# Row maxima from the high parts, a new order of the attention steps, and a flag made in pieces

## The chip, the cores and the metric

One core of a Trainium2 chip runs the whole layer in one launch. Times are device microseconds (us) of that core. TensorE (PE) multiplies, VectorE (DVE), ScalarE (ACT) and GpSimd (POOL) work on tiles in SBUF, and the first two of these three also on PE's results in PSUM; SyncE (SP) issues the DMAs. Each engine works through its own list in order and waits for the others by semaphores.

## The reference

B = 8 sequences of T = 1024 rows with C = 128 columns. R = 64 is the width of the latents.

```python
latent = hidden_states @ W_basis.T
v = hidden_states @ W_v.T + b_v
scores = einsum('bqr,bkr->bqk', latent, latent) * (1.0 / sqrt(R))   # causal mask, then softmax
out = (att @ v) @ W_o.T + b_o

x = x + layernorm(attention(layernorm(x)))
x = x + layernorm(ffn(layernorm(x)))     # ffn: silu(w1 x) * (w2 x), gelu(h1 .), gelu(h2 .), w3 . ; width 512
```

## The kernel before

The scores and the MLP need more than one pass at reduced precision, so values are split into a high part (rounded to float32r) and a low part (what is left), and products are made from the parts.

**Attention.** Sequence b goes through these stages. DVE takes the LN statistics (L626) and POOL the power -1/2 (rstd1, L326); ACT, and in sequence 0 partly DVE, normalise (L417, L645). PE transposes (L943), ACT copies (L423), PE makes the latents (L950) twice, one copy above the other on the 128 partitions. ACT rounds them to lat_hh (L428) and copies the upper 64 partitions to lat_hl (L429); DVE writes the low part into the lower 64 partitions of lat_hl (L669) and into lat_l1 (L672); both are lo_lat. POOL copies the high part to lat_hm (copy_hm, L336). A product of lat_hh with lat_hl is thus high times high plus high times low; the second product of a score (L988) is low times high, with one row more (lat_l1's row R and lat_hm's row R), through which the row maximum is subtracted.

The maxima come first: max_scores (L966) makes 12 products of the rows' tiles with all columns up to the diagonal, in two PSUM banks, DVE takes each one's maximum (take_max, L680 and L684), joins two halves (join_max, L690), PE transposes the maxima to one row (lay_max, L972), and ACT copies it, with the factor -1, to lat_hm's row R (copy_max_row, L451). Then 12 score pieces follow (L986, L988), each with an exp on ACT (L435); POOL zeroes the triangle of the eight diagonal pieces (causal, L345), PE makes the attended values (attend, L1004), ACT copies them (copy_yt, L440), PE projects (project, L1017) into ps_prep, ACT copies the result (copy_o, L446), DVE takes its statistics (post_stats, L697; post_variance, L704 to L712), POOL the power (rstd_post, L351), and DVE adds it to x (add_x1, L719).

**Order.** It is written out by hand, engine by engine. After a start for sequence 0, PE's step(b) for b = 0 to 6 lays scores and attends of sequence b between latents and maxima of sequence n = b + 1 and the transposes of sequence b + 2; ACT's loop, DVE's prep_step(b) and POOL's loop follow the same steps. The last part, `last = 7`, has no maxima to make.

**Weights.** In each step, as w_at says, ACT rounds two or one of the 11 pieces of the MLP's weights (hi_weights, L457) and POOL subtracts (lo_weights, L362; 128x512 each), in even steps two pieces and in odd steps one. In the last part DVE reduces all low parts to one maximum per partition (L891), PE sums them over the partitions (L1147), DVE makes a flag (L896), and PE loads it and chooses between the MLP with and without the low parts (here all are zero, and the shorter one runs). The MLP is a loop over 16 groups of 512 rows.

## Time and profile before

| | |
|---|---|
| median of 3 runs | 559.1 us (558.27 to 560.36) |
| the profiled execution | 557.5 us, its span 555.7 us |
| PE busy | 517.3 us, 93% |
| ACT, DVE, POOL busy | 417.2, 404.3, 131.9 us |
| granted PE clock, mean | 0.987 |

Durations and starts are those of the one profiled execution; its start is 0. A matmul's end is modelled, so two neighbours can overlap in the timeline, and PE's true pace is read from the starts. An fp32 matmul stands as two instructions (x2 for one product). "Idle before" is what the profile sees of a wait, with the engine, tile and line that ended it. A granted clock of 1.00 is 2.4 GHz and of 0.50 is 1.2 GHz.

### The profile page before, as it was taken

Reading aid. Unit: us, or ns where it says so; the run is one execution under the profiler, and the core shown is the slowest. Engines: PE = TensorE matmul, PEld = TensorE weight load, DVE = VectorE, ACT = ScalarE, POOL = GpSimd, SP = SyncE. Lnnn points to the kernel's source line nnn. Section 1 sums busy time; section 2 is a strip of 40 time slices with the busy share of each in tenths; the row PEclk is TensorE's granted clock in tenths of the full one; section 3 lists DMA queues with packets and bytes.
Section 4 is the critical chain, followed back from the end, with each engine's and each line's share of the span. In section 5 each row is a group of like instructions: output and inputs, shape, how many; then the busy total and the mean of one; then the engine's idle time right before and its main releaser. Section 6 shows DMA issues by size and latency. Waiting matters only on the chain.

```text
span 555.7 us, 7724 instructions
## 1 busy us (share of the span) xinstructions
PE 517.3 (93%) x2324; PEld 393.3 (71%) x2324; DVE 404.3 (73%) x1158; ACT 417.2 (75%) x729; POOL 131.9 (24%) x160
## 2 busy tenths in 40 slices
PE   4688998998998888999999999999999999999993
PEld 3356666666665556888888888888888888888782
DVE  4676687687686957687877877967967977876744
ACT  3467677767764469798898897897887887988862
POOL 5224443542543301011211211211201202102021
PEclk9899999999999999999999999999999999999997
DMA  6730000000000000000000000000000000000001
GB/s 171 246 109 1 1 1 0 1 2 0 1 1 1 1 2 2 0 1 19 19 0 19 19 0 19 19 0 19 3 16 19 0 19 19 0 19 19 0 20 38
DMA packets 19096, 11.75 MB, mean 21 GB/s; under 512 B 897, under 2 KB 17666, under 8 KB 19074
## 3 DMA queue, kind: packets, MB, share of 16 engines
q1 hardware_dynamic: 19074, 11.48, 6.9%
q8 instruction: 11, 0.18, 0.1%
q14 instruction: 11, 0.09, 0.1%
HBM read 7.28 MB, written 4.19 MB: 21 GB/s over the span
## 4 chain that ended last, share of the span: by engine, by line
PE 82%; DVE 8%; POOL 4%; ACT 3%; issue 2%; POOLq 0%; DVEq 0%; ACTq 0%
PE ps_h L1173 42%; PE ps_yt L1004 9%; PE ps_g L1173 5%; PE ps_y L1173 5%; PE ps_u L1173 5%; PE ps_prep L1017 3%; PE ps_prep L950 2%; PE ps_s L988 2%; PE ps_s L986 2%; PE ps_max L966 2%; POOL w_lo L362 2%; DVE row_max L684 1%; PE ps_max L972 1%; DVE max_junk L680 1%; PE ps_y L1223 1%
## 5 line engine op out<-in xcount | busy, mean ns | idle before, releaser
L1173 PE MATMUL ps_h<-h_hi,w_hi 128*128 128x512 f32 x512 | 204.7, 400 | 1.7 <-ACT h_full L542 1.1
L1173 PE MATMUL ps_h<-h_lo,w_hi 128*128 128x512 f32 x512 | 202.3, 395 | 0.0
L1173 PEld LDWEIGHTS ps_h<-h_hi,w_hi 128*128 128x128 f32 x512 | 96.2, 188 | 25.8 <-DVE h_lo L789 1.7
L1173 PEld LDWEIGHTS ps_h<-h_lo,w_hi 128*128 128x128 f32 x512 | 96.4, 188 | 22.0
L356 POOL TENSOR_TENSOR ln_rstd<-ln_var,minus_half 128x8 f32<-128x8 f32 (+1 forms) x19 | 27.9, 1466 | 245.3 <-DVE ln_var L250 245.3
L783 DVE SCALAR_TENSOR_TENSOR h_full<-ps_u,scales,gate 128x512 f32<-128x512 f32 x64 | 47.7, 748 | 48.9 <-ACT gate L531 48.9
L1004 PE MATMUL ps_yt<-probs,xa 128*128 128x512 f32 (+1 forms) x192 | 77.2, 502 | 3.2 <-POOL probs L345 3.2
L542 ACT ACTIVATE h_full<-ps_h,scales 128x512 f32<-128x512 f32 x64 | 44.0, 688 | 31.1 <-PE ps_h L1173 22.7
L435 ACT ACTIVATE probs<-ps_s 128x512 f32<-128x512 f32 (+1 forms) x96 | 45.2, 493 | 23.2 <-PE ps_s L988 22.5
L794 DVE TENSOR_TENSOR h_lo<-h_full,h_hi 128x512 fp32r<-128x512 f32 x64 | 44.0, 701 | 17.8 <-ACT h_hi L547 17.8
L799 DVE TENSOR_TENSOR h_lo<-h_full,h_hi 128x512 fp32r<-128x512 f32 x64 | 43.7, 685 | 16.9 <-ACT h_hi L558 16.9
L553 ACT ACTIVATE h_full<-ps_h,scales 128x512 f32<-128x512 f32 x64 | 44.2, 690 | 9.7 <-DVE h_lo L799 6.1
L966 PE MATMUL ps_max<-lat_hl,lat_hh 128*128 128x512 f32 (+2 forms) x96 | 44.8, 489 | 6.9 <-DVE lat_l L672 3.2
L531 ACT ACTIVATE gate<-ps_g,scales 128x512 f32<-128x512 f32 x64 | 44.2, 693 | 8.5 <-PE ps_g L1173 8.4
L986 PE MATMUL ps_s<-lat_hl,lat_hh 128*128 128x512 f32 (+1 forms) x96 | 46.0, 482 | 0.0
L789 DVE TENSOR_TENSOR h_lo<-h_full,h_hi 128x512 fp32r<-128x512 f32 x64 | 42.7, 686 | 3.7 <-ACT h_hi L536 3.5
L1004 PEld LDWEIGHTS ps_yt<-probs,xa 128*128 128x128 f32 x192 | 35.2, 196 | 13.8 <-issue 5.6
L547 ACT CAST h_hi<-h_full 128x512 fp32r<-128x512 f32 x64 | 39.5, 618 | 1.6
L558 ACT CAST h_hi<-h_full 128x512 fp32r<-128x512 f32 x64 | 39.6, 621 | 1.1
L684 DVE TENSOR_REDUCE row_max<-ps_max 128x1 f32<-128x512 f32 x32 | 22.1, 690 | 24.0 <-PE ps_max L966 24.0
L345 POOL TENSOR_SCALAR_AFFINE_SELECT probs<-probs 128x128 f32<-128x128 f32 x64 | 18.2, 298 | 83.8 <-ACT probs L435 83.2
L536 ACT CAST h_hi<-h_full 128x512 fp32r<-128x512 f32 x64 | 37.9, 616 | 0.2 <-DVE h_full L783 0.2
(111 smaller groups left out, 926.1 us busy)
## 6 DMA issues: line engine op xcount, KB each, us to landing
out_dram<-x_sb SPq DMA_DIRECT2D x16, 256.0 KB, 2.3
x_sb<-x_dram SPq DMA_DIRECT2D x7, 512.0 KB, 3.7
w_raw<-w_mlp_t_dram SPq DMA_DIRECT2D x1, 2816.0 KB, 12.1
x_sb<-x_dram SPq DMA_DIRECT2D x2, 256.0 KB, 3.0
w_basis<-w_basis_dup_t_dram SPq DMA_DIRECT2D x1, 64.0 KB, 2.9
w_v_sb<-w_v_dram SPq DMA_DIRECT2D x1, 64.0 KB
w_o_sb<-w_o_t_dram SPq DMA_DIRECT2D x1, 64.0 KB
w_vx<-b_v_dram SPq DMA_DIRECT2D x1, 0.5 KB
```

The lines of the kernel that those rows point to most:

```text
L435: act.activation(probs[:, at:at + end - q], ps_s[:, n % 2, 0:end - q], ACT.Exp, scale=SCALE).then_inc(probs_ready, 1)
L531: act.activation(gate[:, c % 2, :], ps_g[:, c % 2, :], ACT.Silu, scale=scales[:, 0, c:c + 1]).then_inc(gate_ready, 1)
L542: act.activation(h2_full[:, c % 2, :], ps_h[:, c % 2, :], ACT.Gelu, scale=scales[:, 2, c:c + 1]).then_inc(h2_act, 1)
L553: act.activation(h3_full[:, c % 2, :], ps_h[:, c % 2, :], ACT.Gelu, scale=scales[:, 3, c:c + 1]).then_inc(h3_act, 1)
L783: v.scalar_tensor_tensor(out=h1_full[:, c, :], in0=ps_u[:, c % 2, :], scalar=scales[:, 1, c:c + 1], in1=gate[:, c % 2, :], op0=ALU.mult, o ...
L789: v.tensor_tensor(h1_lo[:, c, :], h1_full[:, c, :], h1_hi[:, c, :].bitcast(F32), ALU.subtract).then_inc(h1_ready, 1)
L794: v.tensor_tensor(h2_lo[:, c, :], h2_full[:, c % 2, :], h2_hi[:, c, :].bitcast(F32), ALU.subtract).then_inc(h2_ready, 1)
L799: v.tensor_tensor(h3_lo[:, c, :], h3_full[:, c % 2, :], h3_hi[:, c, :].bitcast(F32), ALU.subtract).then_inc(h3_ready, 1)
L966: pe.matmul(ps_max[:, n % 2, 0:width], lat_hh[p][:, t * P:(t + 1) * P], lat_hl[p][:, k:k + width], start=True, stop=True).then_inc(max_sco ...
L986: pe.matmul(ps_s[:, n % 2, 0:end - q], lat_hh[p][:, k], lat_hl[p][:, q:end], start=True, stop=False)
L1004: ins = pe.matmul(ps_yt[:, h, q - h * BANK:end - h * BANK], xn[b % 3][:, j, :], probs[:, at:at + end - q], start=(j == 0), stop=stop)
L1173: ins = pe.matmul(bank, w[:, chunk, cols], h[:, k, :], start=(k == 0 and n == 0), stop=(k == len(weights) - 1 and n == len(passes) - 1))
```

## The change

The row maxima are made from lat_hh alone. Since lat_hh holds the high part twice, the product is twice the score of the high parts; the row of lat_l1 that multiplies the maximum becomes -0.5 instead of 1, and copy_max_row copies without a factor. max_scores waits for hh_ready only, and scores waits for the other parts. The lists of the engines are reordered: both latents of the next sequence stand at the head of a step, projections 2 and 3 of the sequence before go through the two banks of ps_max, LN statistics of sequence b + 3 stand at the end of a step on DVE, post_variance behind the first two maxima, lo_weights behind all triangles. The flag's reduce is made piece by piece: weigh_lo(b) reduces the pieces that step b made, in the step after, and at the end seven columns are reduced to one. Of the start, the memsets of lat_l1 follow the first two rstd1, sequence 0's second transposes precede its latents, and the statistics of sequence 1 precede its first maxima.

The core of the diff:

```diff
 POOL
-            st.then(pool.memset(lat_l1[0][R:R + 1, :].bitcast(F32), 1.0))
-            pool.memset(lat_l1[1][R:R + 1, :].bitcast(F32), 1.0).then_inc(consts_ready, 1)
-            pool.wait_ge(consts_ready, 1)
             rstd1(0, 0, x_cols)
             rstd1(0, 1, y_cols)
+            pool.wait_ge(ln1_rstd, 2)
+            st.then(pool.memset(lat_l1[0][R:R + 1, :].bitcast(F32), -0.5))
+            pool.memset(lat_l1[1][R:R + 1, :].bitcast(F32), -0.5).then_inc(consts_ready, 1)
+            pool.wait_ge(consts_ready, 1)
             copy_hm(0, 0)
+            rstd1(1)
             copy_hm(0, 1)
-            rstd1(1)
 ...
                 if b > 0:
                     causal(b, 0)
                     causal(b, 1)
+                    causal(b, 2)
+                    causal(b, 3)
-                if b + 2 < B:
+                if 0 < b < B - 2:
                     rstd1(b + 2)
                 elif b + 2 == B:
                     rstd_both(0)
-                if b > 0:
-                    causal(b, 2)
-                    causal(b, 3)
                 if b + 1 < B:
                     copy_hm(b + 1, 0)
                     copy_hm(b + 1, 1)
                 if b > 0:
                     rstd_post(b - 1)
+                if b == 0:
+                    rstd1(2)
                 causal(b, 4)
-                for k in w_at[b]:
-                    lo_weights(k)
                 causal(b, 5)
                 causal(b, 6)
                 causal(b, 7)
+                for k in w_at[b]:
+                    lo_weights(k)
 ACT
             normalise(0, range(0, 2), 0)
-            normalise(0, range(4, 6), 1)
+            normalise(0, range(4, 5), 1)
             copy_xt(0, 0)
+            copy_xt(0, 1)
             round_lat(0, 0)
-            copy_xt(0, 1)
             round_lat(0, 1)
 ...
+                if n < B:
+                    round_lat(n, 0)
                 if b > 0:
                     exp(b, 0)
                     exp(b, 1)
-                    copy_o(b - 1, 2, 0)
-                    copy_o(b - 1, 3, 1)
+                if n < B:
+                    round_lat(n, 1)
+                if b > 0:
+                    copy_o(b - 1, 2, ps_max[:, 0, :] if n < B else ps_prep[:, 0, :])
+                    copy_o(b - 1, 3, ps_max[:, 1, :] if n < B else ps_prep[:, 1, :])
                     exp(b, 2)
                     exp(b, 3)
-                if n < B:
-                    round_lat(n, 0)
                 exp(b, 4)
-                if n < B:
-                    round_lat(n, 1)
+                for k in w_at[b]:
+                    hi_weights(k)
+                copy_yt(b, 0)
                 exp(b, 5)
-                copy_yt(b, 0)
+                if 0 < b < B - 2:
+                    normalise(b + 2, range(0, 4))
 ...
 DVE
+            def weigh_lo(b):
+                v.wait_ge(w_lo_ready, w_at[b].stop)
+                return v.tensor_reduce(lo_parts[:, b:b + 1],
+                                       w_lo[:, w_at[b].start:w_at[b].stop].rearrange("p k n -> p (k n)").bitcast(U32),
+                                       AX_X, ALU.max)
             def prep_step(b):
                 n = b + 1
+                lo_lat(n, 0)
+                if b > 0:
+                    last = post_stats(b - 1, range(2, NG))
+                lo_lat(n, 1)
+                take_max(n, 0, 1)
+                if b == 0:
+                    ln1_variance(2, ln1_stats(2, 1))
+                elif b + 2 < B:
+                    ln1_scale(b + 2)
+                if b > 0:
+                    post_variance(b - 1, last)
+                take_max(n, 2, 3, 4)
+                if b == 0:
+                    ln1_scale(2)
+                take_max(n, 5, 6, 7, 8, 9, 10, 11)
+                join_max(n)
+                post_stats(b, range(0, 2))
+                if b > 0:
+                    weigh_lo(b - 1)
+                    add_x1(b - 1)
+                if b + 3 < B:
+                    ln1_stats(b + 3, 0)
+                    ln1_variance(b + 3, ln1_stats(b + 3, 1))
 ...
-            v.wait_ge(w_lo_ready, WK)
-            v.tensor_reduce(lo_max[:], w_lo[:].rearrange("p k n -> p (k n)").bitcast(U32),
-                            AX_X, ALU.max).then_inc(flag_step, 1)
+            st.then(weigh_lo(B - 2))
+            v.tensor_reduce(lo_max[:], lo_parts[:], AX_X, ALU.max).then_inc(flag_step, 1)
 DVE, the start
-            fold_values()
             ln1_scale(0, 1, y_cols)
-            normalise_first(1, range(6, 8))
-            lo_lat(0, 0)
-            take_max(0, 0, 1, 2, 3)
-            lo_lat(0, 1)
-            take_max(0, 4)
+            normalise_first(1, range(5, 8))
+            fold_values()
             ln1_stats(1, 0)
             ln1_variance(1, ln1_stats(1, 1))
-            take_max(0, 5, 6, 7)
-            centre_output()
+            take_max(0, 0, 1, 2, 3)
+            lo_lat(0, 0)
             ln1_scale(1)
+            take_max(0, 4, 5, 6, 7)
+            lo_lat(0, 1)
             take_max(0, 8, 9, 10, 11)
             join_max(0)
+            centre_output()
+            ln1_stats(2, 0)
 PE
                     pe.matmul(ps_max[:, n % 2, 0:width], lat_hh[p][:, t * P:(t + 1) * P],
-                              lat_hl[p][:, k:k + width], start=True, stop=True).then_inc(max_scores_done, 1)
+                              lat_hh[p][:, k:k + width], start=True, stop=True).then_inc(max_scores_done, 1)
```

PE's step(b) after the change, for b > 0 (S score, A attend, M maximum of the next sequence, P projection, T transposes): latents 0, 1; S0, S1; P2, P3 of b - 1 (into ps_max); S2, S3; A0, A1; S4; A2, A3; M0, M1; S5; M2; A4; M3; S6; M4; A5; M5; P0; S7; M6; A6; M7; P1; M8; S8; A7; M9; S9; M10; A8; S10; M11; S11; A9; T0 of b + 2; A10, A11; T1; lay_max. M0 and M1 wait until ACT has copied P2 and P3; M of number n from 2 on waits until DVE has taken n - 2. In step 0 everything of the sequence before falls away. At the start PE has both transposes of sequence 0, both latents, M0 to M4, lay_max of the first half, M5, S0, S1, and then the rest.

## Rows read from the trace of the kernel before

**Rows 1.** Busy time by stretch: start:end, length; PE, PEld, DVE, ACT, POOL; clock; DMA
```profile
22.75:29.60 6.85, 5.70 (x12) 3.61 (x13) 2.65 (x11) 3.60 (x10) 1.88 (x5) 0.50 0.51 153
92.07:113.19 21.12, 20.27 (x96) 13.99 (x97) 15.99 (x63) 15.25 (x35) 8.76 (x13) 1.00 0.00 1
113.19:134.90 21.71, 20.30 (x96) 14.08 (x97) 16.11 (x63) 15.77 (x36) 9.87 (x14) 1.00 0.01 2
156.01:177.71 21.70, 19.87 (x93) 13.56 (x94) 16.04 (x62) 12.49 (x27) 9.87 (x14) 1.00 0.01 1
177.71:196.57 18.86, 16.42 (x78) 10.88 (x79) 15.51 (x41) 9.10 (x21) 4.17 (x9) 1.00 0.00 1
```

**Rows 2.** Chain that ended last: start, us, what (end of step 0, begin of the MLP)
```profile
49.22 1.03 PE ps_max L972 x8
...
196.57 0.72 PE ps_g L1173 x2
```

**Rows 3.** Timeline of PE, step 4: start, us, line, tiles, count, idle before and releaser
```profile
132.17 0.91 PE L1004 MATMUL ps_yt<-probs,xa 128*128 128x384 f32 x2 [0.49 <-POOL probs L345]
...
134.90 1.03 PE L972 MATMUL ps_max<-ident,row_max 128*1 128x128 f32 x8 [0.92 <-DVE row_max L690]
```

**Rows 4.** Timelines of DVE, ACT and POOL in step 4, from 113 on
```profile
113.05 2.18 DVE L719 SCALAR_TENSOR_TENSOR x_sb<-o_sb,post_rstd,x_sb 128x128 f32<-128x128 f32 x8
115.16 1.64 DVE L626 BATCH_NORM_STATS2 bn<-x_sb 128x6 f32<-128x128 f32 x8
...
117.56 0.87 DVE L697 BATCH_NORM_STATS2 post_bn<-o_sb 128x6 f32<-128x128 f32 x4
...
120.56 0.33 DVE L704 TENSOR_TENSOR post_t<-post_bn 128x8 f32<-128x8 f32 x1
...
121.91 0.69 DVE L669 TENSOR_TENSOR lat_hl<-ps_prep,lat_hh 64x512 fp32r<-64x512 f32 x1 [0.30 <-ACT lat_hh L428]
...
123.22 0.27 DVE L680 CUSTOM_DVE_ANT_0 max_junk<-ps_max,mask_own 128x128 bf16<-128x128 f32 x1
...
116.85 0.82 ACT L446 COPY o_sb<-ps_prep 128x258 f32<-128x258 f32 x2
117.57 0.56 ACT L435 ACTIVATE probs<-ps_s 128x256 f32<-128x256 f32 x2
...
117.72 1.64 POOL L326 TENSOR_TENSOR ln_rstd<-ln_var,minus_half 128x8 f32<-128x8 f32 x1 [0.48 <-DVE ln_var L250]
...
119.82 1.03 POOL L336 TENSOR_TENSOR lat_hm<-lat_hh,ones 64x512 fp32r<-64x512 f32 x1
```

**Rows 5.** Groups by line, whole span: busy us, mean ns of one; idle before
```profile
L362 POOL TENSOR_TENSOR w_lo<-w_raw,w_hi 128x512 fp32r<-128x512 f32 x11 | 13.9, 1276 | 0.0
...
L891 DVE TENSOR_REDUCE lo_max<-w_lo 128x1 f32<-128x5632 uint32 x1 | 6.0, 6011 | 0.0
```

**Rows 6.** Timelines of POOL and DVE at the start, where they meet
```profile
4.43 0.94 POOL L319 MEMSET lat_l<- 1x1024 f32 x1
4.84 0.56 DVE L246 TENSOR_SCALAR ln_mean<-ln_mean 128x4 f32<-128x4 f32 x1
...
35.40 2.03 POOL L336 TENSOR_TENSOR lat_hm<-lat_hh,ones 64x512 fp32r<-64x512 f32 x2
35.47 0.99 DVE L639 SCALAR_TENSOR_TENSOR ln_bias<-ln_mean,ln_rstd 128x8 f32<-128x8 f32 x1 [0.33 <-POOL ln_rstd L326]
```

**Rows 7.** Timelines of ACT, DVE and PE at the start: exp, statistics, lay-out of sequence 0
```profile
19.26 0.98 ACT L435 ACTIVATE probs<-ps_s 128x512 f32<-128x512 f32 x2 [1.57 <-PE ps_s L988]
19.40 1.64 DVE L626 BATCH_NORM_STATS2 bn<-x_sb 128x6 f32<-128x128 f32 x8
...
31.36 0.60 PE L972 MATMUL ps_max<-ident,row_max 128*1 128x128 f32 x4 [0.55 <-DVE row_max L690]
```

**Rows 8.** Timeline of PE in the last stretch before the MLP
```profile
189.10 0.19 PE L1147 MATMUL ps_prep<-ones,lo_max 128*1 128x1 f32 x2 [1.24 <-DVE lo_max L891]
...
190.78 0.71 PE L1017 MATMUL ps_prep<-w_x,yt_sb 128*128 128x129 f32 x4 [0.46 <-DVE lo_flag L896]
```

More of the change, by code:

```diff
@@ L412, in _, with normalise @@
         def _(act):
-            def normalise(b, tiles, h=1):
+            def normalise(b, tiles, h=1, last=True):
                 act.wait_ge(ln1_ready, ln1_nth(b, h))
@@ L473, in _ @@
             exp(0, 1)
-            normalise(1, half_tiles[0])
+            normalise(1, range(0, 2), last=False)
             exp(0, 2)
             exp(0, 3)
+            normalise(1, range(2, 4))
             normalise(1, half_tiles[1])
@@ L502, in _ @@
-                if n < B:
-                    copy_o(b, 0, 0)
-                    copy_o(b, 1, 1)
-                exp(b, 7)
-                for k in w_at[b]:
-                    hi_weights(k)
+                if 0 < b < B - 2:
+                    normalise(b + 2, range(4, 6), last=False)
+                if n < B:
+                    copy_o(b, 0, ps_prep[:, 0, :])
+                if b == 0:
+                    normalise(2, range(0, 4))
+                exp(b, 7)
+                if b == 0:
+                    normalise(2, range(4, 6), last=False)
@@ L508, in _ @@
+                if n < B:
+                    copy_o(b, 1, ps_prep[:, 1, :])
+                if b + 2 < B:
+                    normalise(b + 2, range(6, 8))
                 exp(b, 8)
-                if b + 2 < B:
-                    normalise(b + 2, half_tiles[1])
                 exp(b, 9)
                 if n == B:
-                    copy_o(b, 0, 1)
+                    copy_o(b, 0, ps_prep[:, 1, :])
                 exp(b, 10)
                 exp(b, 11)
-                if n == B:
-                    copy_o(b, 1, 1)
@@ L734, in prep_step @@
                     both_variance(0, x1_stats(1, at=GT))
-                if b > 0:
-                    last = post_stats(b - 1, range(2, NG))
-                lo_lat(n, 0)
-                if b > 0:
-                    post_variance(b - 1, last)
-                if b + 2 < B:
-                    ln1_scale(b + 2)
-                lo_lat(n, 1)
-                take_max(n, 0, 1, 2, 3, 4, 5, 6, 7)
-                post_stats(b, range(0, 1))
-                take_max(n, 8, 9)
-                post_stats(b, range(1, 2))
-                take_max(n, 10, 11)
-                join_max(n)
-                if b > 0:
-                    add_x1(b - 1)
+            def weigh_lo(b):
[3 more added lines that the diff above has]
+                                       AX_X, ALU.max)
             def x1_stats(g, at=0):
@@ L1023, in step @@
                 n = b + 1
+                latents(n, 0)
+                latents(n, 1)
                 if b > 0:
@@ L1026, in step @@
                     scores(b, 1)
-                    pe.wait_ge(xt_ready, HALVES * n + 1)
-                    project(b - 1, 2, 0)
-                    pe.wait_ge(xt_ready, HALVES * n + 2)
-                    project(b - 1, 3, 1)
+                    project(b - 1, 2, ps_max[:, 0, :])
+                    pe.wait_ge(max_row_ready, HALVES * b + 2)
+                    project(b - 1, 3, ps_max[:, 1, :])
                     scores(b, 2)
                     scores(b, 3)
-                    latents(n, 0)
                     attend(b, 0)
-                    latents(n, 1)
+                    attend(b, 1)
                     scores(b, 4)
-                    attend(b, 1)
-                    scores(b, 5)
                     attend(b, 2)
@@ L1072, in step @@
                     transpose_x(b + 2, 0)
+                attend(b, 10)
+                attend(b, 11)
+                if b + 2 < B:
+                    pe.wait_ge(o_ready, NG * b + 2)
+                    transpose_x(b + 2, 1)
                 pe.wait_ge(max_joined, n + 1)
@@ L1128, in _ @@
             scores(last, 1)
-            project(last - 1, 2, 0)
-            project(last - 1, 3, 1)
+            project(last - 1, 2, ps_prep[:, 0, :])
+            project(last - 1, 3, ps_prep[:, 1, :])
             scores(last, 2)
@@ L1151, in _ @@
             pe.wait_ge(flag_step, 3)
-            project(last, 0, 1)
+            project(last, 0, ps_prep[:, 1, :])
             scores(last, 10)
@@ L1155, in _ @@
             pe.wait_ge(o_ready, NG * last + 1)
-            project(last, 1, 1)
+            project(last, 1, ps_prep[:, 1, :])
             attend(last, 6)
@@ L1242, in mlp_step @@
                     pe.wait_ge(o_ready, NG * last + 2)
-                    project(last, 2, 1)
+                    project(last, 2, ps_prep[:, 1, :])
                 if has_y:
```

115 lines of the change are left out of this document (57 added, 58 removed).

## The prediction

> **What bounds the kernel now.** I read the busy time by stage first, then the chain that ended last, then the timelines of one attention step, of the start and of the hand-over to the MLP. The MLP begins at 196.57 [rows 2] and its instructions are untouched, so it moves as a block and only the 196.6 us ahead of it are in question. They fall into a start (to 31.36, when the maxima of sequence 0 are laid out), step 0 (to 49.22), steps 1 to 6 (21.1 us each where b is odd, 21.7 where it is even [rows 1]) and a last stretch of 18.86 [rows 1, 2, 7]. In a step PE is the busiest engine, 20.3 of 21.1 to 21.7 us, DVE has 16, ACT 15, POOL 9 to 10 [rows 1]. What PE loses is seen in two waits: one for a triangle on POOL that stands behind two pieces of w_lo, in even steps only, and one for the joined maxima [rows 3]. The ends of matmuls are modelled; by starts these two gaps are 0.7 and 1.1 us, and smaller ones make 0.2. So a step without waits is about 21.7 - 2.0 = 19.7; adding up products by width in the new order (a 512-column attend 0.86, a score pair 0.46, a maximum 0.23) I get 19.5.
>
> **The steps, with t=0 where the maxima are laid out.** New order on PE: lay-out 0.87, latents 1.75, two scores and two projections to 4.4, scores and attends to 7.4, maxima 0 and 1, score 5, and at 8.1 maximum 2, which waits until DVE has taken maximum 0. Everything that POOL's w_lo and the lo parts held up before is gone from the maxima: they need hh only. But DVE's list grows and turns round. From join to that first maximum it has: four post statistics 0.85, weigh_lo, add_x1 2.1, LN statistics and variance 2.4, lo_lat 1.3, four statistics 0.87, lo_lat 1.3, the maximum 0.28 [rows 4]. weigh_lo is priced by the flag's reduce: 6.01 us for 5632 words is 1.07 ns a word [rows 5], so 0.6 us for one piece and 1.15 for two. That is 9.7 or 10.3 us, started 1.3 before t=0 (after its last maximum, PE still has 2.5 us of attends and transposes, DVE 1.2): 8.5 or 9.0.
>
> **The port that DVE and POOL share.** Rows show DVE operations with two inputs in SBUF standing still while POOL works on large tiles: ln_bias, 128x8, took 0.99 instead of some 0.16, ending where the first of two copy_hm ended, and an LN operation on four columns took 0.56, to the end of a memset [rows 6]. L704 takes 0.33 beside copy_hm, until its end at 120.85 [rows 4]. The change brings three such meetings into each step. First, two pieces of w_lo (1.28 us each [rows 5]) now stand behind the triangles, so that in odd steps add_x1 meets the second: 1.1 us, and the first maximum is taken at 9.6. Second, post_variance now stands behind maxima 0 and 1, just when POOL has its two copy_hm. POOL's path: ACT now rounds the latents' second half and copies two o tiles (0.72) ahead of exp 2, so exp 3 ends at 6.4, where it ended 4.9 after the lay-out (at 118.13) [rows 4]; triangle to 6.8, rstd1 1.6, two copy_hm of 1.0 each [rows 4, 6] to 10.5. DVE's post_variance (0.7 when free) then ends at 11.2, maximum 2 is taken at 11.7. PE needs that for maximum 4, and has 9.65 of work from there to the next lay-out. Hence 21.4 for steps 1 to 5, odd or even, against 21.1 and 21.7: **nothing in five steps** (107.0 against 106.8). Third, join falls at the moment when POOL goes from its last triangle to w_lo; I take join as first, by 0.06 us, and the alternative is below. Without any port waits the steps would be 20.1 and 20.7, some 5 us less in sum. Step 6 has no transposes (0.88) and no wait at its end: about 20.4 against 21.70 [rows 1], a gain of 1.3.
>
> **The flag and the hand-over.** Before, DVE spends 6.0 us on the flag's reduce, PE waits 1.24 for it (1.35 by starts) and 0.46 for the flag (0.63 by starts) [rows 8]. Now only two pieces (1.15) and seven columns (0.2) are left there. add_x1 of sequence 5 starts later by the moved statistics and one piece, 1.4, and by a meeting with w_lo, 1.1; normalise_x1 still ends before PE's transpose. lo_max is then ready about 8.5 after the last lay-out; PE asks at 9.9. No wait. Next late is lo_xt, which waits for ACT's round_xt, then normalise_x1 and the flag: 11.0 after the lay-out (13.0 before), just when PE arrives. Gain 2.0, not 4.7: the reduce hid most of itself already.
>
> **The start.** POOL's two memsets of 0.94 [rows 6] leave the way of the first rstd1 but now follow the second, at 8.1. There normalise_first (now three tiles) meets them. If the tiles wait as the 128x4 operation at 4.84 did [rows 6], the third is ready at 10.75, else at 9.0; I take the first, it is the nearest row. Then transposes, both latents at 11.3 and 12.2 (the second stood at 15 behind the first half's maxima), hh at 13.0, maxima 0 to 3 to 16.2 (copy_hm holds the end of sequence 1's variance for 0.9 on the way), lo_lat, and scores at 17.6, first exp 18.4 against 19.26 [rows 7]. From there to the lay-out at 31.36 it was 12.1 us. In that stand DVE's statistics of sequence 1 (1.64 and 0.8 of variance [rows 7], now done before the maxima), and the stretch 22.75 to 29.60 in which the granted clock was 0.50, the 1.2 GHz level [rows 1], after PE had stood waiting several times. PE is busy 5.7 us in it [rows 1]; at 2.4 GHz that work is about half, so some 2.9 went there. With neither I add up 6.1 us, so lay-out at 24.5: 6.9 gained. x of sequence 1 is there in time: its statistics did not wait for the DMA at 19.40 [rows 7], and the next x was issued behind its landing at 8.4. Step 0 then costs 18.4 instead of 17.86: its two latent halves, the statistics of sequence 2 between maxima 1 and 2, and normalise behind exp 6 make waits of 1.9, 0.7 and 1.1. Loss 0.5.
>
> The tiles have 127 columns, which no row shows beside a long POOL operation. The Trainium skill, VectorE: DVE Perf Modes, section Mode 2×_2P, lets a one-source operation in SBUF take both ports when the outermost dimension is even, or odd and equal on both sides; by that these tiles do meet the memsets and 549.5 stands, while tiles that pass them would make it 547.3. No run here shows it yet.
>
> **Sum.** 6.9 - 0.5 - 0.2 + 1.3 + 2.0 = 9.5. The profiled execution took 557.5 with a span of 555.7, so it would be 548.0; the median of the runs, 559.1, lies 1.6 higher: 549.6, said as 549.5.
>
> **Rivals.** (1) The port waits less than I priced: the start unblocked (-2.2) and part of the 5 us of the steps: 543 to 547.3. For it: the small operations come between two POOL instructions, as ln_bias did. Against: 0.99 and 0.33 repeat exactly. (2) The clock falls to 1.2 GHz once in the start again, as after the waits before 22.75: +3, 552.5; or join comes behind w_lo in each step: +0.2 in odd and +0.4 in even ones by the first-maximum chain, 551 to 552; both, 554. For the clock: PE still stands from 9.3 to 10.8 and in pieces up to 17.6. (3) Slower than before: DVE and POOL close a ring. If the LN variance comes later than 6.8 after the lay-out (5.9 in my sum), rstd1, both copy_hm, post_variance and maximum 4 shift with it one to one. From 8.5 on each of six steps is 1.7 longer and all is given back: 560 and more; 563 at 9.0. It takes 2.6 us more on DVE than the rows give, say w_lo blocking add_x1 in both parities and weigh_lo at twice its price. (4) The flag's pieces don't leave the hand-over, because w_lo of the last two pieces lands late: 551.5; against it, POOL is free from 4 us before weigh_lo.
>
> **How the numbers follow.** Forecast 0.40 (548 to 551), rival 1 0.28, rivals 2 and 4 0.25 (551 to 556), rival 3 0.05, and 0.02 below 543. The range 543 to 556 leaves out rival 3 and the far ends. Faster by over 0.5% (under 556.3; about what a measurement here can tell from no change): 0.91. Within: 0.05. Slower: 0.04.
>
> **What would show it.** Right: lay-out of sequence 0 at 24 to 25 and no stretch at clock 0.50 before it; steps of 21.2 to 21.6 without the odd-even difference, PE's longest wait ahead of maxima 2 and 4 and none at the lay-out; L704 ending where copy_hm ends; PE's flag product without a wait, 16.9 us from the last lay-out to the MLP. Wrong: steps near 20 (port), first exp after 20 us, or a wait at the lay-out (join behind w_lo).

## The result, and the profile after

The changed kernel takes 541.2 us (median of 4 runs, 540.74 to 543.36) beside 559.7 for the kernel before on the same chip (558.27 to 560.49): a ratio of 0.968, interval 0.9645 to 0.9714. The forecast was 549.5 with a range of 543 to 556. The profiled execution took 541.3 with a span of 539.5, 16.2 less than the 555.7 of before. On the chip on which e15_changed_again ran the same two kernels the difference of the medians is 15.4 us (557.5 and 542.1), where it is 18.5 here: executions of the kernel before differ by more than its profile shows (see e1_pad).

Marks are the products that lay out the maxima (line 994 now) and the first product of the MLP (line 1196), as in [rows 2, 7]:

| stretch | before | after | forecast of the difference | measured |
|---|---|---|---|---|
| start, to the lay-out of sequence 0 | 31.36 | 23.92 | -6.9 | -7.4 |
| step 0 | 17.86 | 18.58 | +0.5 | +0.7 |
| steps 1 to 5 together | 106.8 | 107.4 | +0.2 | +0.6 |
| step 6 | 21.70 | 20.53 | -1.3 | -1.2 |
| last stretch, to the MLP | 18.86 | 17.27 | -2.0 | -1.6 |
| ahead of the MLP, in sum | 196.57 | 187.69 | -9.5 | -8.9 |
| MLP, from its first product to the end of the span | 359.1 | 351.8 | 0 | **-7.3** |

(An MLP's length is the difference of a span, which the page gives to 0.1 us, and a start; it is good to 0.1.) So the attention came out within 0.6 us of its sum, and most of the miss is one line: the MLP, of which not one instruction was changed, is 7.3 us shorter. The chain that ended last shows where. These are its pieces of one of the MLP's groups of 512 rows (start, duration, what; 64 products into ps_h, then 8 into ps_y). Before:

```profile
219.10 14.93 PE ps_h L1173 x64
234.02 1.87 PE ps_y L1173 x8
```

After:

```profile
210.15 14.53 PE ps_h L1196 x64
224.68 1.81 PE ps_y L1196 x8
```

Nothing is waited for in these pieces, in either kernel; each product simply takes less: 14.93 / 64 = 233 ns before, 14.53 / 64 = 227 ns after. A group is 0.40 + 0.06 = 0.46 us shorter, and 16 groups make 7.4. The page says the same in its costliest groups (line, engine, operation, count | busy us, mean ns | idle before): PE's products lose 7 ns, the loads of weights that run beside them stay at 188. Before, the first two of these groups had a mean of 400 and 395 ns; such durations overlap, so the pace is read from the chain.

```profile
L1196 PE MATMUL ps_h<-h_hi,w_hi 128*128 128x512 f32 x512 | 201.3, 393 | 1.7 <-ACT h_full L556 1.1
L1196 PE MATMUL ps_h<-h_lo,w_hi 128*128 128x512 f32 x512 | 199.4, 389 | 0.0
L1196 PEld LDWEIGHTS ps_h<-h_hi,w_hi 128*128 128x128 f32 x512 | 96.2, 188 | 22.7 <-DVE h_lo L813 1.7
L1196 PEld LDWEIGHTS ps_h<-h_lo,w_hi 128*128 128x128 f32 x512 | 96.2, 188 | 19.3
```

The steps, by stretch (steps 3, 4 and 6 and the last stretch; busy time and count of PE, weight loads, DVE, ACT, POOL, then the granted clock), to be held against [rows 1]: DVE has grown from 16 to 18 us, odd and even steps are alike, and PE stands idle for 1.3 us in each, where it was 0.85 in the odd and 1.4 in the even one.

```profile
85.36:106.86 21.50, 20.18 (x99) 13.89 (x96) 18.01 (x64) 15.41 (x36) 9.85 (x14) 1.00 0.00 1
106.86:128.38 21.52, 20.17 (x98) 13.88 (x96) 18.02 (x65) 15.93 (x37) 8.96 (x14) 1.00 0.00 1
149.88:170.42 20.54, 19.27 (x91) 13.04 (x89) 17.08 (x61) 12.16 (x27) 8.09 (x13) 1.00 0.00 1
170.42:187.69 17.27, 15.81 (x77) 10.36 (x74) 12.68 (x45) 9.35 (x21) 6.65 (x11) 1.00 0.00 1
```

PE's waits in step 4, which answer to [rows 3]: those for the triangle and at the lay-out (128.38, without a wait) are gone, and two others stand ahead of maxima 2 and 4. The first is put down to ACT, whose copy ended at about the same time; what maximum 2 waits for by the program is DVE's maximum 0, taken at 115.88.

```profile
115.95 0.45 PE L988 MATMUL ps_max<-lat_hh 128*128 128x384 f32 x1 [0.85 <-ACT yt_sb L445]
118.45 0.47 PE L988 MATMUL ps_max<-lat_hh 128*128 128x512 f32 x1 [0.50 <-DVE row_max L694]
128.38 0.82 PE L994 MATMUL ps_max<-ident,row_max 128*1 128x128 f32 x6
```

DVE and POOL in the same step, which answer to [rows 4]: ln_bias (ln1_scale, which stands just ahead of post_variance), an operation that takes 0.15 elsewhere, stands still until POOL's second copy_hm ends at 117.07; the six small operations of post_variance follow, and maximum 2 is taken at 118.3.

```profile
115.61 0.27 DVE L694 CUSTOM_DVE_ANT_0 max_junk<-ps_max,mask_own 128x128 bf16<-128x128 f32 x1
116.16 0.94 DVE L653 SCALAR_TENSOR_TENSOR ln_bias<-ln_mean,ln_rstd 128x8 f32<-128x8 f32 x1
117.66 0.17 DVE L726 TENSOR_TENSOR post_v<-post_v,post_t 128x8 f32<-128x8 f32 x1
117.75 0.55 DVE L694 CUSTOM_DVE_ANT_0 max_junk<-ps_max,mask_own 128x384 bf16<-128x384 f32 x1
```

```profile
115.03 2.04 POOL L339 TENSOR_TENSOR lat_hm<-lat_hh,ones 64x512 fp32r<-64x512 f32 x2
```

### The profile page after: what moved, and what is told of

It reads as the page before. It is cut to its first block, busy times and chain, and to the rows that moved or that the text cites. A ratio compares the mean times of both kernels' runs of the same rounds, so it can differ in the third digit from the quotient of the medians.

```text
span 539.5 us, 7730 instructions
## 1 busy us (share of the span) xinstructions
PE 506.1 (94%) x2324; PEld 390.9 (72%) x2324; DVE 412.7 (76%) x1166; ACT 416.5 (77%) x728; POOL 133.3 (25%) x160
## 4 chain that ended last, share of the span: by engine, by line
PE 75%; DVE 17%; ACT 3%; issue 2%; POOL 1%; DMA 1%; POOLq 0%; DVEq 0%; ACTq 0%
PE ps_h L1196 42%; PE ps_yt L1028 6%; PE ps_g L1196 5%; PE ps_y L1196 5%; PE ps_u L1196 5%; PE ps_max L988 2%; DVE max_junk L694 2%; DVE x_sb L733 2%; DVE lat_hl L683 2%; DVE lat_l L686 2%; PE ps_s L1010 2%; DVE bn L640 2%; DVE post_bn L711 2%; PE ps_prep L1041 2%; PE ps_s L1012 1%
## 5 line engine op out<-in xcount | busy, mean ns | idle before, releaser
L1196 PE MATMUL ps_h<-h_hi,w_hi 128*128 128x512 f32 x512 | 201.3, 393 | 1.7 <-ACT h_full L556 1.1
L1196 PE MATMUL ps_h<-h_lo,w_hi 128*128 128x512 f32 x512 | 199.4, 389 | 0.0
L1028 PE MATMUL ps_yt<-probs,xa 128*128 128x512 f32 (+1 forms) x192 | 74.4, 491 | 0.7 <-POOL probs L348 0.7
L988 PE MATMUL ps_max<-lat_hh 128*128 128x512 f32 (+2 forms) x96 | 46.5, 499 | 10.9 <-DVE row_max L694 8.3
L823 DVE TENSOR_TENSOR h_lo<-h_full,h_hi 128x512 fp32r<-128x512 f32 x64 | 43.8, 687 | 16.2 <-ACT h_hi L572 16.2
L1010 PE MATMUL ps_s<-lat_hl,lat_hh 128*128 128x512 f32 (+1 forms) x96 | 41.5, 436 | 1.3 <-DVE lat_l L686 0.9
L694 DVE CUSTOM_DVE_ANT_0 max_junk<-ps_max,mask_own 128x128 bf16<-128x128 f32 (+1 forms) x64 | 29.9, 485 | 15.5 <-PE ps_max L988 15.4
L1028 PEld LDWEIGHTS ps_yt<-probs,xa 128*128 128x128 f32 x192 | 34.0, 190 | 10.5 <-issue 5.0
L561 ACT CAST h_hi<-h_full 128x512 fp32r<-128x512 f32 x64 | 39.5, 618 | 1.6
L572 ACT CAST h_hi<-h_full 128x512 fp32r<-128x512 f32 x64 | 39.8, 623 | 1.1
L401 POOL TENSOR_TENSOR x_sb<-x_sb,y_ln 128x512 f32 (+1 forms) x15 | 24.7, 1647 | 55.0 <-DVE y_ln L837 55.0
```

The costliest lines, as they stand in the source:

```text
L823: v.tensor_tensor(h3_lo[:, c, :], h3_full[:, c % 2, :], h3_hi[:, c, :].bitcast(F32), ALU.subtract).then_inc(h3_ready, 1)
L988: pe.matmul(ps_max[:, n % 2, 0:width], lat_hh[p][:, t * P:(t + 1) * P], lat_hh[p][:, k:k + width], start=True, stop=True).then_inc(max_sco ...
L1010: pe.matmul(ps_s[:, n % 2, 0:end - q], lat_hh[p][:, k], lat_hl[p][:, q:end], start=True, stop=False)
L1028: ins = pe.matmul(ps_yt[:, h, q - h * BANK:end - h * BANK], xn[b % 3][:, j, :], probs[:, at:at + end - q], start=(j == 0), stop=stop)
L1196: ins = pe.matmul(bank, w[:, chunk, cols], h[:, k, :], start=(k == 0 and n == 0), stop=(k == len(weights) - 1 and n == len(passes) - 1))
```

## Experiments on the MLP: the same instructions at other addresses

**Theory and rivals.** The tiles stand one behind the other in each partition, each rounded up to 32 bytes. The new tile lo_parts (28 bytes) stands early in that order, so nearly every tile behind it moved by 32 bytes, h1, h2 and h3 of the MLP among them; the weights w_hi stand ahead of it and did not move. Theory: the pace of a product depends on these addresses. Rivals: the place of the loop's code, or the state in which the new attention leaves the engines.

**e1_pad**: the kernel before with the changed kernel's addresses.

```diff
         lo_max = sb("lo_max", [P, 1])
+        pad = sb("pad", [P, 7])
```

> The kernel before with an unused tile of 128x7 float32 behind lo_max, where the changed kernel has lo_parts: not one instruction is changed, but every later tile stands 32 bytes higher in its partition, as in the changed kernel. Theory A (the 7.3 us that the MLP became shorter, 359.1 to 351.8 us from its first product, come from the addresses of its tiles): the MLP takes 351.8, neighbouring products into ps_h start 226 ns apart and not 231 to 235, and the total is 7.3 less than before, 552.4, the attention staying at its 196.6. Rival B (the place of the loop's code or the state in which the changed attention leaves the engines): no change, 559.7, MLP 359.1.

Measured: 550.7 us (ratio 0.9857, 0.9833 to 0.9881), 7.2 less than before on its chip. The profiled execution took 552.8, with a span of 550.7, and its MLP 550.7 - 198.9 = 351.8.

```profile
221.36 14.55 PE ps_h L1174 x64
```

The part ahead of the MLP took 198.9 here, and 199.4 in e3_pad32 below, where 196.6 was expected: the start is 2.5 and 3.0 us longer in these two profiles, with the first maxima laid out at 18.41 and 18.79 instead of 15.99. In both the products up to about 32 us keep the pace of the 1.2 GHz level, though the record of the granted clock has 1.00 there: two attends with 512 columns take 2.08 us, as much as in the kernel before, where 0.50 is granted. Pieces of the chain, the kernel before first:

```profile
23.90 2.07 PE ps_yt L1004 x2
```

```profile
26.83 2.08 PE ps_yt L1005 x2
```

So a granted clock of 1.00 in a row does not by itself mean the 2.4 GHz pace, and the padded kernels are best compared by their MLP alone. That longer executions of the kernel before have the same start is likely, but not shown: it has one trace.

**e2_same_addresses**: the changed kernel with the addresses of before.

```diff
-        lo_max = sb("lo_max", [P, 1])
-        lo_parts = sb("lo_parts", [P, B - 1])
+        lo_all = sb("lo_all", [P, B])
+        lo_max, lo_parts = lo_all[:, 0:1], lo_all[:, 1:B]
```

> The changed kernel with lo_parts in the unused part of lo_max's own 32 bytes, so that every later tile keeps the address that it has in the kernel before; the instructions are the changed kernel's. Theory A (addresses): the MLP takes 359.1 again, products into ps_h 231 to 235 ns apart, attention to 187.7 as in the changed kernel, total 541.2 + 7.3 = 548.5, which is what the sum for the attention alone forecast. Rival B (code or the attention's order): 541.2, MLP 351.8.

Measured: 549.5 us (ratio 0.9848, 0.9822 to 0.9874), the MLP 547.6 - 188.4 = 359.2.

```profile
210.89 14.92 PE ps_h L1196 x64
```

The two together settle it: 32 bytes that nobody reads give the old kernel the short MLP, and taking them out of the new one gives it the long MLP back. What is left to the change proper is 549.5, beside 558.0 of before on the same chip: 8.5 us.

**e3_pad32** and **e4_pad96**: the kernel before with 32 or 96 bytes ahead of the MLP's own tiles only ([P, 8] and [P, 24]).

```diff
         with ExitStack() as two:
+            sb("pad", [P, 8], F32, two)
             gate = sb("gate", [P, 2, BANK], F32, two)
```

> The kernel before with 32 bytes ahead of the MLP's own tiles only (gate, h1, h2, h3 and what follows): h1_hi goes from byte 164960 to 164992, a multiple of 128, while xt_hi, xt_lo and all tiles of the attention stay. Theory A1 (the tiles that PE reads in the MLP, h1, h2 and h3, do it): MLP 351.8, total 552.4. Theory A2 (it is xt_hi and xt_lo or a tile of the attention that moved in the changed kernel): MLP 359.1, total 559.7. Attention 196.6 in both.

> The kernel before with 96 bytes ahead of the MLP's own tiles: h1_hi at 165056, a multiple of 64 but not of 128. If a multiple of 64 is enough, MLP 351.8 and total 552.4 as with 32 bytes. If it takes 128, MLP 359.1 and total 559.7. For the second speaks that products of xt_hi and xt_lo start 231 to 235 ns apart in the kernel before, where these tiles stand at 109120, 64 above a multiple of 128.

Measured: 552.8 us (0.9892, 0.9858 to 0.9925) and 553.8 (0.9917, 0.9886 to 0.9948); MLP 551.5 - 199.4 = 352.1 and 551.9 - 197.8 = 354.1. So it is the MLP's own tiles. With 96 bytes the pace lies between the two that were expected, 14.65 / 64 = 229 ns: it is neither a matter of 64 nor of 128 bytes alone.

```profile
220.31 14.65 PE ps_h L1174 x64
```

**e7_aligned**: the changed kernel with every streamed tile at a multiple of 128 bytes (32 bytes ahead of xt_hi, 64 ahead of xt, 96 ahead of the MLP's tiles).

> The changed kernel with 32, 64 and 96 bytes of padding ahead of xt_hi, ahead of xt and ahead of the MLP's tiles, so that every tile that a matmul streams (xt_hi, xt_lo, probs, xt, lat_hh, lat_hl, lat_hm, and h1 to h3 as before) begins at a multiple of 128 bytes; in the changed kernel xt_hi, xt_lo and probs stand at 96 and xt and the latents' tiles at 32 above one. Instructions are the changed kernel's. If the address of the streamed tile sets the pace also there, the products of xt_hi and xt_lo start 226 ns apart instead of 231 to 235: 256 of them by 7 ns are 1.8 us, MLP 350.0; in the attention score products with 512 columns gain as much, at most some 0.1 to 0.2 us a step where PE sets the time: total 538.5 to 539.4. If only the MLP's own tiles matter: 541.2, MLP 351.8.

Measured: 548.2 us (0.9805, 0.9767 to 0.9843), 7 more than the changed kernel, which no theory had expected. The MLP takes 546.1 - 188.4 = 357.7. One of its groups:

```profile
210.90 14.93 PE ps_h L1199 x64
```

A rounder address is thus not the better one: h1_hi now stood at 165120, a multiple of 256, and in the changed kernel at 164992, which is 128 above one. So do the weights, w_hi at 49280. From this came the next pair: that the tile's place against the weights counts, modulo 256.

**e9_aligned_128more** (e7_aligned with 128 bytes more ahead of the MLP's tiles) and **e10_w_hi_moved** (the kernel before; only w_hi changes its place modulo 1024):

```diff
+        sb("pad0", [P, 248])
         w_hi = sb("w_hi", [P, WK, HID], F32R)
+        sb("pad1", [P, 8])
         w_lo = sb("w_lo", [P, WK, HID], F32R)
```

> The kernel of e7_aligned with 128 bytes more ahead of the MLP's tiles: h1_hi at 165248, which is 128 above a multiple of 256 as w_hi (49280) and as in the changed kernel (164992), where e7_aligned had it at a multiple of 256. So far products into ps_h start on average 226.7 ns apart with h at 128 above a multiple of 256, 229 at 192, 232.4 at 0 and 233.4 at 96. If this residue decides (theory R): 226.7 again, MLP 351.8 or up to 1.8 less, total 540 to 541. If a longer period decides (164992 is 128 above a multiple of 512 and 1024, 165248 is not) or another of the moved tiles (theory O): MLP 354 to 359, total 543 to 548.

> The kernel before with the weights w_hi 992 bytes higher and everything behind them 1024 bytes higher: h1_hi stays at 96 above a multiple of 256, 512 and 1024, and w_hi comes to 96 as well, where it stood at 128. Theory R1 (what counts is where the streamed tile stands against the weights that are loaded at the same time): products 226.7 ns apart, MLP 351.8, total 552.4. Theory R2 (only the streamed tile's own address counts): 233.4 ns, MLP 359.1, total 559.7.

Measured: 542.1 us (0.9705, 0.9666 to 0.9744) with an MLP of 540.7 - 188.9 = 351.8, and 550.6 us (0.9852, 0.9815 to 0.9888) with 548.5 - 196.4 = 352.1. Of e10_w_hi_moved:

```profile
218.92 14.53 PE ps_h L1175 x64
```

Here the tiles kept their residue of 96, and bringing the weights to 96 gave the short pace: what counts is the distance between the streamed tile and the weights. All kernels together:

| kernel | h1_hi minus w_hi, modulo 256 | us for 64 products | ns each | MLP, us |
|---|---|---|---|---|
| before | 224 | 14.93 | 233 | 359.1 |
| e2_same_addresses | 224 | 14.92 | 233 | 359.2 |
| e7_aligned | 128 | 14.93 | 233 | 357.7 |
| e4_pad96 | 64 | 14.65 | 229 | 354.1 |
| changed, e1_pad, e3_pad32, e9_aligned_128more, e10_w_hi_moved | 0 | 14.51 to 14.55 | 227 | 351.8 to 352.1 |

In e9 the distance is an odd multiple of 256, so 512 is not asked for, and e7 shows that 128 is not enough.

**e14_ring_aligned** asks whether xt_hi and xt_lo matter too. In e9 and here they stand at the weights' residue, and behind the first few their products start 227 ns apart in place of 231 to 235. It builds on e13_ring, below.

> e13_ring with the layout of e9_aligned_128more, in which xt_hi and xt_lo too stand like w_hi at 128 above a multiple of 256. There the 256 products of xt_hi and xt_lo started 227 ns apart, not 231 to 235, and yet the MLP took 351.8 as before. Theory (in each group these products are followed by a wait, so their pace is hidden): the same time as e13_ring within 0.5 us. Rival (the products' 1.5 us count): 1.0 to 1.5 us less than e13_ring.

Measured: 532.7 us (0.9563, 0.9542 to 0.9583) against 534.0 (0.9567, 0.9554 to 0.958) of e13_ring, and an MLP of 351.7 against 351.9: nothing that could be told apart. By the starts, the eight products ahead of the transposes gain 47 ns in a group (1.59 us from the first to the last, where it was 1.63), and the eight behind them take some 20 to 40 ns longer than before; 16 x 47 ns would be 0.8 us, of which 0.2 is seen.

## Experiments on the attention

**e5_variance_later**: does post_variance hold the step where it stands on DVE, behind the wait beside copy_hm and ahead of maximum 2?

```diff
-                if b > 0:
-                    post_variance(b - 1, last)
                 take_max(n, 2, 3, 4)
+                if b > 0:
+                    post_variance(b - 1, last)
```

> The changed kernel with post_variance behind maximum 4 of a step and no longer behind maximum 1, where it stands still until POOL's two copy_hm end. Theory (DVE's wait for the shared port is on the path of steps 1 to 5): in the changed kernel PE waits 0.85 us ahead of maximum 2 and 0.50 ahead of maximum 4; maximum 2 is now taken 0.65 us earlier, the second wait goes, the first stays, since DVE's list from the join to the first maximum is as long as it was: steps of 21.0 instead of 21.5, five times, total 541.2 - 2.5 = 538.7. Rival (PE, or POOL's chain of triangle, power and copies, sets the step whatever DVE does there): steps of 21.5, total 541.2. ln_bias, 128x8, stays where it is and still takes 0.94.

It was ln_bias, ahead of post_variance, that stood still in step 4 of the changed kernel, and it does so here too; the edit takes six small operations out of the way behind that wait and leaves the wait itself:

```profile
113.41 0.93 DVE L653 SCALAR_TENSOR_TENSOR ln_bias<-ln_mean,ln_rstd 128x8 f32<-128x8 f32 x1
```

Measured: 539.1 us (0.9645, 0.9607 to 0.9683). Steps 1 to 5 are 19.80, 20.78, 21.06, 20.77 and 21.07, 3.9 less in sum than the changed kernel's (2.5 was expected). PE's wait ahead of maximum 4 is gone and the one ahead of maximum 2 is as it was:

```profile
113.20 0.44 PE L988 MATMUL ps_max<-lat_hh 128*128 128x384 f32 x1 [0.86 <-ACT yt_sb L445]
```

**e6_flag_at_end**: the flag in one reduce at the end again.

```diff
-                    weigh_lo(b - 1)
 ...
-            st.then(weigh_lo(B - 2))
-            v.tensor_reduce(lo_max[:], lo_parts[:], AX_X, ALU.max).then_inc(flag_step, 1)
+            v.wait_ge(w_lo_ready, WK)
+            v.tensor_reduce(lo_max[:], w_lo[:].rearrange("p k n -> p (k n)").bitcast(U32),
+                            AX_X, ALU.max).then_inc(flag_step, 1)
```

> The changed kernel with the flag's reduce as one instruction over all low parts at the end, as in the kernel before, and none in the steps. Theory 1 (steps 1 to 5 are held by post_variance behind copy_hm, so the 0.6 or 1.2 us that DVE saves ahead of the first maximum only turn the wait ahead of maximum 2 into one ahead of maximum 4): steps stay at 21.5; at the end lo_max comes 4.6 later, PE's flag product, which has some 2.0 in hand, waits 2.6 and the flag after it 0.6; total 541.2 + 3.2 = 544.4. Theory 2 (what stands ahead of the first maximum on DVE sets the step one to one): steps of 20.7, total 541.2 + 3.2 - 4.0 = 540.4, the pieces give nothing in all.

Measured: 547.2 us (0.9789, 0.9751 to 0.9828). Theory 1 holds: steps 1 to 5 stay at 21.4 to 21.5, though DVE has 0.6 or 1.2 us less to do in them, and the last stretch grows from 17.27 to 20.99. PE waits 2.37 for the reduce, and right behind that wait its granted clock stands at 0.52 for 6.8 us (the timeline, and the stretches with columns as above):

```profile
182.16 0.19 PE L1170 MATMUL ps_prep<-ones,lo_max 128*1 128x1 f32 x2 [2.37 <-DVE lo_max L914]
```

```profile
174.00:182.50 8.50, 6.13 (x27) 3.87 (x26) 8.39 (x15) 3.47 (x7) 2.09 (x3) 0.98 0.00 0
182.50:189.30 6.80, 6.80 (x20) 4.87 (x21) 4.34 (x18) 2.44 (x6) 1.35 (x4) 0.52 0.01 2
```

**e8_memsets_later**: `pool.wait_ge(xn_dve_ready, 2)` ahead of the two memsets of lat_l1.

> The changed kernel with POOL's two memsets of lat_l1 held until DVE's last normalise_first tile is done. In the changed kernel these three tiles of 127 columns take 2.01 us, two of them ending with a memset each, where the two tiles ahead of the memsets took 0.60. Theory (the tiles stand still for the memsets): three tiles take 0.9, the second transposes start 1.1 earlier and all that follows with them: lay-out of sequence 0 at 22.8 instead of 23.9 and total 540.1; the memsets then lie beside fold_values, which PE does not need yet. Rival (another engine, ACT's tiles or w_basis, is just as late): 541.2.

Measured: 543.2 us (0.9706, 0.9663 to 0.9749), no gain. The tiles did stand still for the memsets: in the changed kernel the three take 2.01 us, to 10.46, and free of the memsets 0.85, to 9.31.

```profile
8.40 0.95 POOL L331 MEMSET lat_l<- 1x1024 f32 x1
8.45 2.01 DVE L659 TENSOR_SCALAR xa<-x_sb,ln_mean,ln_rstd 128x127 f32<-128x127 f32 x3
```

Of e8_memsets_later:

```profile
8.46 0.85 DVE L660 TENSOR_SCALAR xa<-x_sb,ln_mean,ln_rstd 128x127 f32<-128x127 f32 x3
9.44 0.96 POOL L332 MEMSET lat_l<- 1x1024 f32 x1 [1.09 <-DVE xa L660]
```

But the first lay-out comes only 0.8 earlier (14.70, was 15.53), and in this execution the clock fell to 0.53 for 3.45 us behind it, so that from there to the second lay-out it took 9.78 instead of 8.39. What the move is worth without that stays open.

**e11_wait_lo** (maxima of sequences 1 to 7 wait for lo_ready too) and **e12_high_alone** (the kernel before with the high parts alone, order untouched):

```diff
                     if n == 0 or n == max_first:
-                        pe.wait_ge(hi_ready, HALVES * b + h + 1)
-                        pe.wait_ge(lo_ready, HALVES * b + h + 1)
+                        pe.wait_ge(hh_ready, HALVES * b + h + 1)
 ...
-                              lat_hl[p][:, k:k + width], ...
+                              lat_hh[p][:, k:k + width], ...
```

> The changed kernel in which the maxima of sequences 1 to 7 wait for the low parts too, as in the kernel before, though they still use the high parts only. What is asked is what the freedom from the low parts is worth in the steps. In a step of the changed kernel the first lo_lat ends 0.7 us before PE comes to maximum 0, and the second stands ahead of maximum 0 on DVE, on which PE's maximum 2 waits anyway. Theory (in the steps it is worth nothing): 541.2, steps 21.5, first to last maxima unchanged. Rival (it is what shortens or holds the steps): each step longer by 0.5 or more, 544 and above.

> The kernel before with the first part of the change alone: maxima from lat_hh, waiting for hh only, the row of -0.5, the copy without a factor, and scores waiting for the other parts; every list keeps its old order. Theory (the high parts earn only what the order lets them): DVE still writes the low parts ahead of the maxima, so in the start maximum 0 is taken some 0.5 us and maximum 4 some 0.7 us earlier, steps stay at 21.1 and 21.7, the MLP at 359.1: total 558.5. Rival (the high parts themselves carry the start's gain of 7): 553 or less.

Measured: 542.6 us (0.9717, 0.9676 to 0.9758), steps 21.37 and 21.51 to 21.52 as in the changed kernel; and 558.2 us (0.9995, 0.9976 to 1.0014). Both times are as expected: the high parts earn nothing by themselves, nor does the freedom from the low parts in the steps. What gains is the order that they allow; that order without the high parts was not run. In its parts the trace of e12_high_alone is not what was expected: the lay-out of sequence 0 comes 2.7 us earlier (28.66), with 3.45 us at the 1.2 GHz level ahead of it where the kernel before has 6.85, and step 0 takes 19.52 instead of 17.86, with another such stretch in it.

**e13_ring**: post_variance as in e5_variance_later, and two more things out of DVE's way ahead of maximum 2.

```diff
-                take_max(n, 5, 6, 7, 8, 9, 10, 11)
+                take_max(n, 5, 6, 7)
+                if b > 0:
+                    weigh_lo(b - 1)
+                take_max(n, 8, 9)
+                if b + 3 < B:
+                    ln1_stats(b + 3, 0)
+                take_max(n, 10, 11)
 ...
-                    weigh_lo(b - 1)
 ...
-                    ln1_stats(b + 3, 0)
```

> The changed kernel with three things taken out of DVE's list between the join and the first maximum or from beside copy_hm: post_variance behind maximum 4 as in e5_variance_later, the flag's piece behind maximum 7, and the first half of the LN statistics behind maximum 9, where DVE stands idle for 0.8 and 0.7 us a step. Theory (the list of DVE from the join to maximum 2 closes the ring of a step): with post_variance alone the wait ahead of maximum 4 went and the one ahead of maximum 2 stayed at 0.86; now 1.4 to 2.0 us leave the list, that wait goes too, and steps 1 to 5 come to 19.9 to 20.2, 1.4 less than the changed kernel's 21.5: 7 us in five steps, total 541.2 - 7 = 534. Rival (PE or POOL's chain holds the step at 20.8, as with post_variance alone): 538.

**e15_changed_again**: the changed kernel on the same chip.

> The changed kernel itself, so that it stands on the same chip as the two kernels that build on it: 541.2.

Measured: 534.0 us (532.7 to 534.8) against 542.1 (541.4 to 543.7) of the changed kernel and 557.5 of before; ratios 0.9567 (0.9554 to 0.958) and 0.9726 (0.9712 to 0.9739). Steps 1 to 5 are 19.78, 19.78, 20.20, 19.78 and 20.18, 7.7 less in sum, and step 6 is 18.92, 1.6 less. In the steps of 19.78 PE has no gap left; in those of 20.2, steps 3 and 5, 0.25 us. Steps 3 and 4 of e13_ring:

```profile
84.48:104.68 20.20, 19.95 (x99) 13.98 (x96) 18.73 (x64) 15.41 (x36) 9.88 (x14) 1.00 0.00 0
104.68:124.46 19.78, 19.78 (x99) 13.87 (x97) 17.51 (x64) 15.60 (x37) 8.92 (x14) 1.00 0.01 1
```

So DVE's list from the join to maximum 2 is what held the steps of the changed kernel, and this version beats both kernels. It does so with ln_bias still waiting for copy_hm, in step 4:

```profile
112.94 0.98 DVE L653 SCALAR_TENSOR_TENSOR ln_bias<-ln_mean,ln_rstd 128x8 f32<-128x8 f32 x1
```

## Why the prediction was wrong, and where it was right

**The step that failed** is in its first paragraph: the MLP's "instructions are untouched, so it moves as a block". They are untouched, but the tiles that they read are not where they were. The step took the same instructions for the same time and set at nothing what came to 7.3 us: a product of 128 x 512 takes 227 ns and not 233 once its tile stands 32 bytes further on. With these 7.3 the forecast would have been 542.2, inside the changed kernel's runs. The rest of the 8.3 us between 549.5 and 541.2 is two small terms. The attention gained 0.6 less than its sum, which takes 0.6 back; and the sum carried over the 1.6 us by which the median of before lies above its profiled execution, which the changed kernel doesn't have (541.2 and 541.3). e2_same_addresses, the change without the shift, takes 549.5; that this is the forecast to the tenth is luck, since before takes 558.0 on its chip and the gain there is 8.5, where 9.5 was forecast. The range could not hold it, since no rival let the MLP change. The diff did show the cause, one line that allocates lo_parts ahead of nearly all tiles; I read it as a cost of nothing.

**The start** (-6.9, measured -7.4): the lay-out was expected at 24 to 25 without a stretch at the lower clock and came at 23.92 without one. The first exp came at 17.79, where 18.4 was forecast, and from there it took 6.13, where the sum had 6.1. (The terms that the sum names, 1.64, 0.8 and 2.9, would leave 6.8 of the 12.1; the 6.1 was added up anew, and the rows bear it out.)

```profile
17.79 0.98 ACT L440 ACTIVATE probs<-ps_s 128x512 f32<-128x512 f32 x2 [1.05 <-PE ps_s L1012]
```

The 2.9 us that were put on the clock are borne out by e13_ring, whose start is the changed kernel's up to the lay-out: there the clock stood at 0.51, the 1.2 GHz level, from 16.40 to 23.25, and from the first to the second lay-out it took 11.28 us, against 8.39 in the profile of the changed kernel.

```profile
15.06:16.40 1.34, 0.66 (x5) 0.44 (x5) 1.33 (x3) 0.57 (x1) 1.29 (x2) 0.94 1.05 408
16.40:23.25 6.85, 6.67 (x18) 4.91 (x18) 4.05 (x11) 4.81 (x12) 1.17 (x4) 0.51 0.81 269
23.25:26.34 3.09, 2.40 (x17) 1.90 (x16) 2.08 (x7) 1.17 (x2) 0.00 (x0) 1.00 0.56 170
```

Rival 2 is therefore not dead, it comes by execution: the changed kernel's own second profile (e15_changed_again) has a stretch of 3.45 us at the lower clock in step 0, which takes 19.43 there and 18.58 in the first. That the first profile has no such stretch is in part luck: of the eleven profiles of kernels with this start, two have one ahead of the lay-out (e8_memsets_later, e13_ring), seven in step 0, which is then 19.42 to 19.50 long, and three in neither (the first, e5_variance_later and e6_flag_at_end).

**The tiles of 127 columns** were priced as meeting the memsets, and they did: three take 2.01 us beside the memsets and 0.85 without them (e8_memsets_later), and the third is done at 10.46, where 10.75 was forecast. By the Trainium skill, VectorE: DVE Perf Modes, section Mode 2×_2P, a one-source operation in SBUF with the same odd outermost dimension on both sides may take both ports; this trace agrees.

**Steps 1 to 5** (21.4 forecast, 21.35 to 21.52 measured): the odd-even difference is gone, PE's waits stand ahead of maxima 2 and 4 and none at the lay-out, copy_hm ended DVE's wait. The ring was right by its terms. In step 4, PE was to ask for maximum 2 at 8.1 after the lay-out (106.86), DVE to have taken maximum 0 at 9.0 and maximum 2 at 11.7; PE asked at 8.24, and they were taken at 9.02 and 11.44. One sign came otherwise in step 4: the operation that ended where copy_hm ended is ln_bias, which the sum did not have there, and not the first of post_variance (L704 before). The estimate that steps without port waits would be 5 us shorter in sum was not put to the test: no run takes those waits away. The 3.9 us of e5_variance_later and the 7.7 of e13_ring come from a shorter list on DVE ahead of maxima 2 and 4, with ln_bias waiting as before. What a step takes without PE's waits was read as 19.7; in e13_ring it is 19.78.

**The flag** (-2.0, measured -1.6): PE no longer waits for it: it asks 10.0 after the lay-out, where 9.9 was forecast, and finds it done. That most of the reduce's 6.01 us had been hidden was right too. In the profile of e6_flag_at_end bringing the reduce back makes the last stretch 3.7 longer and the span 3.4 (542.9 beside 539.5), near the 3.2 that were expected, though in another way: a wait of 2.4 us, then a stretch at the lower clock, which was not foreseen. Its median lies further off (a ratio to before of 0.979 against 0.968, 6 us); where the rest is lost stays open.

**Rivals.** Port waits smaller than priced (1): no, they repeat. Ring closed beyond the forecast (3): the ring is there, but at its forecast size. Pieces late (4): no.

## What to carry to other kernels

Where a change adds or resizes a tile, list the addresses of all tiles before and after, and put the tiles that a long run of products streams at the same residue modulo 256 bytes as the weights that they run with; here that was 7 us of 559 for 32 bytes, and more alignment in itself lost it again. Check a "same instructions, same time" by its rows: the duration of one repeated piece, before and after. And price a new order by the ring that it closes: which list of which engine lies between two of PE's waits, and which of its items can stand in another's gap.

## What the runs showed of the hardware that was not expected

- A float32r product of 128 x 512 that follows others without a gap takes 227 ns where streamed tile and weights agree modulo 256 bytes, and 229 to 233 ns at distances of 64, 128 and 224. Other distances were not tried. Each product's weights load (188 ns) runs beside the product ahead of it, so a meeting of the two reads is near at hand as the reason; that is argued, no run separates it.
- The pace is not noise. From start to start the products of the kernel before alternate between 235 and 231 or 232 ns, those of e4_pad96 repeat 226, 229, 232, those of e7_aligned repeat a pattern of seven (230, 232, 241, 232, 231, 232, 228) in some groups and alternate between 237 or 238 and 229 or 230 in others, and those of the changed kernel are nearly all 226 or 227, after some irregular ones behind a pause.
- The record of the granted clock can stand at 1.00 while the products keep the pace of the 1.2 GHz level (e1_pad, up to about 32 us: 2.08 us for two attends, beside 2.07 at 0.50); the products' own starts tell.
- In e6_flag_at_end one wait of 2.4 us deep in the kernel was followed by 6.8 us at the 1.2 GHz level.
